# Row maxima turned unsplit, and blocks of scores moved between the T products of a gated cross-attention kernel

### What does this kernel compute?

```python
# x (8, 256, 512), ctx (8, 256, 128); 32 query heads over 8 kv heads, head size 16
x = x + tanh(g_xattn[0]) * attention(layernorm(x), ctx, ctx)   # softmax(q k^T / 4) v
h = layernorm(x)
x = x + tanh(g_ffn[0]) * ((silu((h @ gate_w.T) * gate_s) * ((h @ up_w.T) * up_s)) @ down_w.T) * down_s
# gate_w, up_w (1408, 512), down_w (512, 1408): entries -1, 0, 1
```

### Which lines change?

The maxima are transposed as they are, and VectorE makes both parts from the transposed tile, a rounded copy and a difference, into the first and third 16 rows of a tile of 48 rows whose middle 16 rows are zero; one DMA of the 48 rows goes to `q_st`, which has one row more per head. GpSimd's split is gone, as is ScalarE's copy in the first units. The four blocks of scores of a unit stand behind the first, third, fifth and seventh T product instead of the third, fourth, sixth and eighth, and the turn of the output goes ahead of the fifth T product. The first unit's maxima are turned one block earlier, and their transfer is issued ahead of the second batch of keys, of x and of the scales. The sums of low words start later and the four maxima of low words are done in units 22 to 26 instead of in unit 29; moves of weights start two units later.

```diff
--- before.py
+++ after.py
@@ -43,8 +43,8 @@
 UKV = KV // 2
 NPART = 4
 ZROW = NPART * D
-HIROW, LOROW = ZROW + 1, ZROW + 2
-SROWS, DROWS = ZROW + 1, ZROW + 3
+HIROW, MROWS = ZROW + 1, 3
+SROWS, DROWS = ZROW + 1, ZROW + 1 + MROWS
 VW = 32
 F = 1408
 IT = F // P
@@ -82,21 +82,26 @@
 W_ORDER += [("load", n) for n in range(WPIECES - WLEAD, WPIECES)]
 
 
+FIRST_MOVE = 2
+
+
 def weight_moves(b, k):
 
-    at = sum(2 if v % UNITS == 2 and v < 4 * UNITS else 1 for v in range(UNITS * b + k))
-    return W_ORDER[at:at + (2 if k == 2 and b < 4 else 1)] if b < B - 1 else []
-
-
-SUMMED = WPIECES - 4
+    u = UNITS * b + k
+    at = sum(2 if v % UNITS == 2 else 1 for v in range(FIRST_MOVE, u))
+    return W_ORDER[at:at + (2 if k == 2 else 1)] if FIRST_MOVE <= u < ALL - UNITS else []
+
+
 HALF = WIDE // 2
-
-
-def halves_summed(b, k):
-
-    u = UNITS * b + k
-    first = u - 6 + (u > 17)
-    return range(first, min(first + (2 if u == 17 else 1), 2 * SUMMED)) if 6 <= u else ()
+MAXED = {22: 8, 23: 9, 25: 10, 26: 11}
+SUMMED = [n for n in range(WPIECES) if n not in MAXED.values()]
+
+
+def halves_summed(u):
+
+    if 8 <= u < 24:
+        return [u - 8]
+    return [2 * u - 36, 2 * u - 35] if 26 <= u < 30 else []
 
 
 HEAD = 2
@@ -106,11 +111,6 @@
 
     first = PAIRS * (u + HEAD)
     return [divmod(n, PAIRS) for n in range(first, min(first + PAIRS, PAIRS * UNITS * B))]
-
-
-def turned_early(u):
-
-    return u + 1
 
 
 def x_loaded(b):
@@ -145,7 +145,7 @@
         down_row = sb(top, "down_row", [P, E])
         down_gate = sb(top, "down_gate", [P, E])
         low_words = [sb(top, f"low_words{h}", [P, HALF], BF16) for h in range(2)]
-        low_table = sb(top, "low_table", [P, 2 * SUMMED + WPIECES - SUMMED])
+        low_table = sb(top, "low_table", [P, 2 * len(SUMMED) + len(MAXED)])
         low_col = sb(top, "low_col", [P, 1])
         low_flag = sb(top, "low_flag", [1, 1], I32)
         minus_half = sb(top, "minus_half", [P, CT])
@@ -175,8 +175,7 @@
         o_sb = sb(att, "o_sb", [P, UG * S])
         rden = sb(att, "rden", [P, UG * ST, PAIRS])
         negmax = [sb(att, f"negmax{h}", [P, UH * ST]) for h in range(2)]
-        m_parts = [sb(att, f"m_parts{h}", [P, 2, UH * ST], F32R) for h in range(2)]
-        m_rows = [sb(att, f"m_rows{h}", [2 * UH * ST, P]) for h in range(2)]
+        m_rows = [sb(att, f"m_rows{h}", [MROWS * UH * ST, P], F32R) for h in range(2)]
         s_ps = [ps(att, f"s_ps{h}", [P, 2 * ST, T]) for h in range(2)]
         t_ps = [ps(att, f"t_ps{h}", [P, UG * S]) for h in range(2)]
         o_ps = ps(att, "o_ps", [P, UG * S])
@@ -213,6 +212,7 @@
         x_first = [sem(f"x_first{t}") for t in range(ST)]
         x_in = [sem(f"x_in{n}") for n in range(XSLOTS)]
         ones_set = sem("ones_set")
+        rows_zeroed = sem("rows_zeroed")
         first_turned = sem("first_turned")
         first_hi = sem("first_hi")
         first_lo = sem("first_lo")
@@ -235,7 +235,6 @@
         s_done = sem("s_done")
         max_done = sem("max_done")
         m_hi_done = sem("m_hi_done")
-        m_lo_done = sem("m_lo_done")
         m_turned = sem("m_turned")
         m_copied = sem("m_copied")
         m_in = [sem(f"m_in{h}") for h in range(2)]
@@ -341,7 +340,8 @@
             def place_maxima(u):
 
                 sp.wait_ge(m_copied, u + 1)
-                sp.dma_start(q_st[u % QSLOTS][HIROW:LOROW + 1, :, :].bitcast(F32), m_rows[u % 2][:, :]).then_inc(m_in[u % 2], 16)
+                sp.dma_start(q_st[u % QSLOTS][HIROW:DROWS, :, :].bitcast(F32),
+                             m_rows[u % 2][:, :].bitcast(F32)).then_inc(m_in[u % 2], 16)
 
             def load_weights(n):
                 sp.wait_ge(w_copied[n], 16)
@@ -376,24 +376,29 @@
                 sp.dma_start(q_st[n][ZROW:SROWS, :, :].bitcast(F32), o_sb[0:UH * S // P, 0:P]).then_inc(q_zeroed[n], 16)
             sp.dma_start(gates[:, 0:1], g_xattn.partition_broadcast(P)).then_inc(gates_in, 16)
             sp.dma_start(gates[:, 1:2], g_ffn.partition_broadcast(P)).then_inc(gates_in, 16)
-            for k in range(UNITS):
+            for k in range(UNITS - 1):
                 pass_first_high(k)
             load_v(0)
-            sp.wait_ge(keys_done, 2)
-            load_k(1)
+            place_maxima(0)
+            pass_first_high(UNITS - 1)
             load_x(2)
-            place_maxima(0)
-            sp.dma_start(gs_col[:, :], gate_s).then_inc(scales_in, 16)
-            sp.dma_start(us_col[:, :], up_s).then_inc(scales_in, 16)
-            sp.dma_start(down_row[:, :], down_s.partition_broadcast(P)).then_inc(scales_in, 16)
+
+            def load_scales():
+                sp.dma_start(gs_col[:, :], gate_s).then_inc(scales_in, 16)
+                sp.dma_start(us_col[:, :], up_s).then_inc(scales_in, 16)
+                sp.dma_start(down_row[:, :], down_s.partition_broadcast(P)).then_inc(scales_in, 16)
 
             def step(b, k, first, last):
                 u = UNITS * b + k
                 norming = not last and b is not NORMS
+                if u == 0:
+                    place_maxima(1)
+                    sp.wait_ge(keys_done, 2)
+                    load_k(1)
                 if u + 4 < ALL:
                     pass_q(u + 4)
-                if turned_early(u) < ALL:
-                    place_maxima(turned_early(u))
+                if 0 < u < ALL - 1:
+                    place_maxima(u + 1)
                 if k == 0 and b >= 2:
                     store_x1(b - 2)
                 if k == 2 and last:
@@ -401,6 +406,8 @@
                 if k == 2 and not last:
                     sp.wait_ge(v_done, 2 * TT * (b + 1))
                     load_v(b + 1)
+                if b == 1 and k == 1:
+                    load_scales()
                 if k == 3 and norming:
                     sp.wait_ge(keys_done, 2 * (b + 2))
                     load_k(b + 2)
@@ -418,7 +425,7 @@
                     else:
                         copy_weights(n)
             def next_x(b, k):
-                if k == 1:
+                if k == (1 if b else 2):
                     if b >= 2:
                         sp.wait_ge(x1_stored, 16 * (b - 1))
                     waited(sp, sp_passed)
@@ -547,17 +554,6 @@
                 keys_high(b, h)
                 keys_low(b, h)
 
-            def split_maxima(u):
-
-                pool.wait_ge(max_done, PAIRS * (u + 1))
-                if u >= 2:
-                    pool.wait_ge(m_turned, u - 1)
-                waited(pool, pool_passed)
-                pool.tensor_scalar(m_parts[u % 2][:, 0, :], negmax[u % 2][:, :], 1.0, 0.0, ALU.mult, ALU.add).then_inc(m_hi_done, 1)
-                pool.wait_ge(m_hi_done, u + 1)
-                pool.tensor_tensor(m_parts[u % 2][:, 1, :], negmax[u % 2][:, :], m_parts[u % 2][:, 0, :].bitcast(F32),
-                                   ALU.subtract).then_inc(m_lo_done, 1)
-
             def values(b, h, reused):
                 pool.wait_ge(v_in, 16 * (b + 1))
                 if reused:
@@ -582,7 +578,6 @@
             keys_for(0, 0)
             keys_for(0, 1)
             norm_batch(1, True)
-            split_maxima(0)
             pool.wait_ge(tanh_done, 1)
             values(0, 0, False)
             queries(1, 0, True)
@@ -591,12 +586,13 @@
             def step(b, k, first, last):
                 u = UNITS * b + k
                 norming = not last and b is not NORMS
-                if turned_early(u) < ALL:
-                    split_maxima(turned_early(u))
+                if k == 0 and not first and not last:
+                    keys_for(b + 1, 0)
                 if k == 0 and not last:
-                    keys_for(b + 1, 0)
                     queries(b + 1, 1, True)
                 if k == 1:
+                    if first:
+                        keys_for(b + 1, 0)
                     if norming:
                         norm_batch(b + 2, True)
                     if not first:
@@ -691,7 +687,7 @@
 
                 dve.wait_ge(s_done, PAIRS * u + t + 1)
                 if t == 0 and u >= 2:
-                    dve.wait_ge(m_lo_done, u - 1)
+                    dve.wait_ge(m_turned, u - 1)
                 dve.tensor_reduce(negmax[u % 2][:, 4 * t:4 * t + 4], s_ps[t % 2][:, :, :], AX.X, ALU.max,
                                   negate=True).then_inc(max_done, 1)
 
@@ -714,7 +710,7 @@
             def largest_low_word(n):
 
                 dve.wait_ge(w_in[n], 16)
-                at = 2 * SUMMED + n - SUMMED
+                at = 2 * len(SUMMED) + list(MAXED.values()).index(n)
                 dve.tensor_reduce(low_table[:, at:at + 1], w_sb[:, piece(n)].bitcast(U16)[:, ::2], AX.X,
                                   ALU.max).then_inc(low_maxed, 1)
 
@@ -724,16 +720,24 @@
                 dve.tensor_tensor(qt_parts[c][:, 1, halves, :], src.rearrange("p (j s) -> p j s", s=S),
                                   qt_parts[c][:, 0, halves, :].bitcast(F32), ALU.subtract).then_inc(done, 1)
 
-            def copy_maxima(u):
```

(87 more changed lines are left out.)

### What did one profiled run look like?

The page is one execution under the profiler, slowest core; times in us unless marked ns, Lnnn a source line. Parts: engine busy times, 40 slices in busy tenths (PEclk is TensorE's granted clock), DMA queues, the critical chain, the costliest instruction groups (busy, mean ns, idle before and its releaser), DMA issues.

```text
span 526.3 us, 7958 instructions
## 1 busy us (share of the span) xinstructions
PE 494.8 (94%) x2711; PEld 363.5 (69%) x2711; DVE 297.7 (57%) x452; ACT 254.7 (48%) x453; POOL 246.6 (47%) x309
## 2 busy tenths in 40 slices
PE   4799999999999999999699999999999999999994
PEld 3775656665656666556368888888888888888883
DVE  6737879888888877789623333425244333432224
ACT  1046778888888878787632223222232222232221
POOL 6746476766675866344123143432525225341222
PEclk9959999999999999999999999999999999999998
DMA  6946877878897857771105000140001500012002
GB/s 170 215 102 170 239 200 220 245 209 223 249 242 199 213 157 202 199 215 44 42 0 201 1 1 0 61 179 0 0 0 60 179 0 0 14 66 80 1 0 82
DMA packets 39154, 61.58 MB, mean 117 GB/s; under 512 B 4609, under 2 KB 24145, under 8 KB 38609
## 3 DMA queue, kind: packets, MB, share of 16 engines
q1 hardware_dynamic: 37696, 59.31, 39.8%
q10 hardware_dynamic: 1424, 1.84, 1.7%
HBM read 35.40 MB, written 17.04 MB: 100 GB/s over the span
## 4 chain that ended last, share of the span: by engine, by line
PE 49%; DVE 2%; issue 0%; DVEq 0%; ACT 0%
PE gu_ps L1242 31%; PE acc_ps L1253 15%; PE gu_ps L1092 1%; DVE low_table L718 1%; PE o_ps L1075 1%; DVE y_sb L827 0%; PE t_ps L1061 0%; PE tr_ps L1083 0%; DVE y_sb L831 0%; DVE attn L708 0%; DVE hid L820 0%; DVE silu L815 0%; DVEq L126 0%; ACT probs L896 0%; DVE rden L703 0%
## 5 line engine op out<-in xcount | busy, mean ns | idle before, releaser
L896 ACT ACTIVATE probs<-t_ps 128x512 f32<-128x512 f32 x256 | 148.0, 597 | 37.8 <-PE t_ps L1061 23.5
L695 DVE TENSOR_REDUCE negmax<-s_ps 128x4 f32<-128x1024 f32 x128 | 150.6, 1217 | 23.7 <-PE s_ps L1043 23.5
L1242 PE MATMUL gu_ps<-xt_hi,w_sb 128*128 128x512 f32 x352 | 139.1, 395 | 0.4 <-DVE hid L820 0.4
L1242 PE MATMUL gu_ps<-xt_lo,w_sb 128*128 128x512 f32 x352 | 139.0, 395 | 0.0
L636 POOL TENSOR_TENSOR hid_lo<-hid,hid_hi 128x512 fp32r<-128x512 f32 x44 | 57.0, 1295 | 144.4 <-ACT hid_hi L995 144.4
L1061 PE MATMUL t_ps<-q_st,keys 67*128 67x512 f32 x256 | 111.8, 452 | 5.0 <-DMA q_st<-m_rows 3.3
L815 DVE SCALAR_TENSOR_TENSOR silu<-th,gu_ps 128x512 f32<-128x512 f32 x44 | 30.3, 688 | 136.8 <-ACT th L987 136.8
L1043 PE MATMUL s_ps<-keys,q_st 65*128 65x256 f32 x512 | 84.6, 288 | 1.3 <-DMA q_st<-qt_parts 1.3
L1043 PEld LDWEIGHTS s_ps<-keys,q_st 65*128 65x128 f32 x512 | 80.2, 194 | 6.7 <-issue 1.7
L987 ACT ACTIVATE th<-gu_ps,half_gs 128x512 f32<-128x512 f32 x44 | 30.3, 689 | 108.5 <-PE gu_ps L1242 108.5
L1242 PEld LDWEIGHTS gu_ps<-xt_hi,w_sb 128*128 128x128 f32 x352 | 66.1, 188 | 17.3 <-issue 0.8
(11 more groups left out here) (77 smaller groups left out, 441.4 us busy)
## 6 DMA issues: line engine op xcount, KB each, us to landing
q_st<-qt_parts SPq DMA_DIRECT2D x120, 128.0 KB, 3.9
w_scratch<-weights SPq DMA_DIRECT2D x16, 528.0 KB, 4.6
w_sb<-w_scratch SPq DMA_DIRECT2D x16, 528.0 KB, 4.9
x_scratch<-x_ring SPq DMA_DIRECT2D x8, 512.0 KB, 3.7
c_res<-x_scratch SPq DMA_DIRECT2D x4, 1024.0 KB, 5.3
out<-y_sb SPq DMA_DIRECT2D x16, 256.0 KB, 2.0
x_ring<-x SPq DMA_DIRECT2D x7, 512.0 KB, 5.8
k_raw<-ctx_t SPq DMA_DIRECT2D x28, 128.0 KB, 2.9
```

Source lines behind the costliest of these rows:

```text
L695: dve.tensor_reduce(negmax[u % 2][:, 4 * t:4 * t + 4], s_ps[t % 2][:, :, :], AX.X, ALU.max, negate=True).then_inc(max_done, 1)
L896: act.activation(probs[n % PSLOTS][:, :], t_ps[j % 2][:, :], ACT.Exp, scale=RSCALE).then_inc(exp_done, 1)
L1242: mm = pe.matmul(gu_ps[slot][:, half, :], as_kind(w[:, k, i * P:(i + 1) * P]), as_kind(part[:, k, :]), start=(k == 0 and part is xt_hi), s ...
```

### What were the times without the change?

| what | value |
|---|---|
| device time, median of 3 | 529.45 us (528.78 to 532.77) |
| the profiled execution: its time, its span | 528.13 us, 526.3 us |
| TensorE matmul busy | 494.8 us (94%) |
| VectorE, ScalarE, GpSimd busy | 297.7, 254.7, 246.6 us |
| 256 T products (line 1061) | 111.8 us busy |
| 512 products of scores (line 1043) | 84.6 us busy |
| 32 transfers of maxima (line 344) | 16 KB each |

### What was predicted before the run?

TensorE was taken to bound the attention stage. Savings of 2.5 (start's wait), 4 (clock), 4 (later units) and 3.5 (end), 14 us of 529.45, gave 516 us, between 508 and 524.

### Did it help?

Run time went up by 3.3%.

| | before | after |
|---|---|---|
| device time, median of 6 runs each | 528.61 us (525.67 to 532.77) | 546.20 us (540.96 to 548.81) |
| ratio, 95% interval | 1 | 1.0327 (1.0283 to 1.0372) |
| the profiled execution: its time, its span | 528.13 us, 526.3 us | 544.17 us, 542.4 us |
| mean granted clock of TensorE in it | 0.983 | 0.963 |

The change makes the kernel slower by 3.3%, about 17.6 us. The table by stretch of the kernel after (engines' busy time, then clock, DMA share, GB/s) answers to the earlier trace rows.

A forecast was written before the change was run, and what follows sets the result against it.

The forecast's parts named there:

- The start, 2.5 us of wait and 4 us of clock: First T product's 3.3 us wait for row maxima: 2.5 us back; half clock from 28 to 40 us: 4 us counted.
- The end, 3.5 us from the four reductions of low words: Four reductions, 4.7 us on VectorE, delay the last copy of maxima; moved into earlier units, about 3.5 us saved.
- Each later unit, 4 us in sum: Later units lose GpSimd's split (TensorE waited 5.8 us in 16 waits); scores between T products cover late exponentials: 4 us.
- VectorE gets a second small operation per unit, off TensorE's path.: In each later unit, VectorE's added small operation was claimed to lie off TensorE's path; no time was given for it.
- The way to end slower, at 533 us: Rows leave later, next first T product comes sooner: 30 units wait some 0.6 us each, 18 us; slower, chance 0.05.

### Why was the prediction wrong?

The prediction was 516 us, faster, in the range of 508 to 524; measured were 546.2 us, against 528.6 before.

The main cause is the new places of the blocks of scores together with the unsplit turn of the maxima. Each alone costs nothing: with only the new places put into the kernel before, it took 526.8 us, and with the unsplit turn (and the new start, low words and moves of weights) but the blocks and the moved loads put back, 526.4 us, both no different from 527.9. With both, and only the loads put back, it took 537.0 us, 10.6 us more. With the blocks alone put back into the changed kernel it took 530.8 us instead of 546.2. The second cause is the loads: putting the third load of x and the scales back made the changed kernel 9.2 us faster.

In the traces the pair uses up the time that the maxima's rows had in hand. A transfer of rows landed a median of 1.22 us before the T product that reads it (units 9 to 27 of 32) in the kernel before, 0.88 us with the new places alone, 0.19 us with the unsplit turn alone, and 0.04 us with both. The wait is the smaller part of the price: with both (and the loads put back) TensorE waited 5.4 us for rows from 80 to 225 us, against 1.8 us with the unsplit turn alone, but it was at half clock for 17.1 us of units 9 to 27, which at half speed is about 8.5 us, against none. That late rows lead to half clock at the new places is read from the traces and not shown by a run: with the unsplit turn alone, nine of 19 T products also started only upon the landing, against 10 in the changed kernel, and the clock stayed up.

Point by point:

- *The start, 2.5 us of wait and 4 us of clock.* Right in mechanism and low in size. From 24 to 40 us the granted clock was 1.00, where it had been 0.50 from 28 to 40 us, and after two units the kernel was about 8 us ahead.
- *The end, 3.5 us from the four reductions of low words.* About right: the last interval between turns shrank from 8.75 to 7.59 us, and from the last turn to the end of the span it was 1.7 us less, 2.9 us in all. But the last interval was also down to 7.79 us with the new places alone, where the reductions had not moved, so its 1.2 us need not be theirs.
- *Each later unit, 4 us in sum.* Here the prediction failed. Undisturbed units did fall from 7.2 to about 7.0 us. But the sum took TensorE's waits of the kernel before and struck out the one for the split, as if no other could take its place.
- *"VectorE gets a second small operation per unit, off TensorE's path."* This is the step that failed. The operation, 0.28 us, and the taller transfer, 2.99 us from issue to landing instead of 2.33 in the median, lie in the way from the turn to the next unit's first T product, and the block that was moved ahead of the turn (four products, about 0.5 us) no longer fills that way. By this estimate, 0.28 + 0.66 + 0.5 us, it is more than the 1.22 us that were there; measured alone, the new places took 0.34 us of them and the unsplit turn, with the start, low words and weights that came with it, 1.03. VectorE was idle enough; what had to be priced was the chain turn, rows, transfer, T product, against the work of TensorE beside it.
- *The way to end slower, at 533 us.* The late transfer was named, with 0.05 of chance and 0.6 us in each of 30 units. It came in fewer units (nine waits, 10.2 us from 20 to 260 us) and at a higher price, as TensorE ran at half clock behind such waits: 37.5 us of half clock in the attention part, against 13.7 before, all of which was at the start. In units 9 to 27 putting the blocks back saved 9.4 us, of which four half-clock stretches of together 13.7 us are about 6.8.
- *The moved loads were not priced at all.* The load of x, one step later, made VectorE wait 5.46 us and TensorE 5.21, and one unit took 16.5 us instead of 7.2; the scales ahead of a transfer of rows made it land after 5.9 us, and another unit took 12.4. In both the clock also fell. With both issued early again these units took 7.2 and 7.0 us. A third unit of 11.4 us near the end, behind rows that landed after 4.8 us, came with the moved pieces of weights in the queue; no run put these back alone, so this cause is read from the order of issues and not shown.

The Trainium skill, page TensorE: Matmul & The Clock Gate, section HAM oscillation, tells of a kernel whose waits for DMA between bursts of products each put the clock down, so that it pays beyond the wait itself. The trace of the changed kernel agrees in one unit: after a wait of 1.80 us for the rows, sixteen products of the weighing took 3.09 us instead of 1.92. But a wait for rows of 0.68 us with the blocks put back brought no fall, so not every such wait did so here.

What stays open: why the clock falls behind waits of 0.3 to 0.6 us in some units and not in others. With the blocks put back, five waits for rows after interval 8 (2.1 us in all up to 235 us, the longest 0.68) brought no fall; in the changed kernel a wait of 0.32 us ahead of the first T product was followed by half clock, in the same unit as that longest one. With the first block placed ahead of the first T product and the loads put back, no rows of units 9 to 27 were late, and a wait of 0.41 us for VectorE was followed by half clock. How much of the lateness is the second operation, how much the 48 rows and how much the moved weights in the queue was not run apart.

### What carries over to other kernels?

Before a block of work is moved, ask what it was hiding: write down the chain that runs beside it (here turn, copy, transfer, product) and the time that it has in hand, from the landing of the transfer to its reader, which a list of waits does not show while it is positive. Look at the least of it too: here the median was 1.22 us, and every fourth unit had 0.66 us or less. Two edits that each fit within that time can be harmless alone and costly together, as 526.8 and 526.4 us against 537.0 show, so test them together. A late small transfer is worth looking up in the order of issues: here 24 KB landed after 5.9 us behind scales, weights, x and queries, and after 2.7 at the least. A load that is moved out of one crowd may stand ahead of rows in the next.

### What was not expected of the hardware?

- The mean granted clock varies from run to run of one kernel, and the time with it: the changed kernel took 540.96 us at 0.966 and 548.81 us at 0.954. A difference of 0.012 of some 545 us is 6.5 us of clock, beside 7.9 us of time.
- Waits of TensorE of 0.3 to 0.5 us behind the weighing did no harm in the kernel before (3.8 us in 10 waits from 80 to 225 us, at a clock of 1.00), while waits of the same length ahead of it were followed by half clock in part of the units of the kernels with the first block at its new place or ahead of the first T product. The Trainium skill, page TensorE: Matmul & The Clock Gate, section A second HAM failure mode: psum-queue depth-cycling, tells of short idle times between groups of products that make the clock oscillate. The run with the first block ahead of the first T product and the loads put back, with its wait of 0.41 us for a PSUM tile, agrees with it; the kernel before, with its own short waits and a steady clock, shows that the length alone does not decide.
- A transfer of 24 KB in 48 rows took 2.65 us at the least from issue to landing, one of 16 KB in 32 rows 2.27 us, and its issue 0.77 us instead of 0.67.
